# A state-space and attention block on one core: half of the state sums added on VectorE, spreads written by ScalarE

## The edit

In chunks with even numbers VectorE adds the two states (a step called `add`) and TensorE sums them with one product with the identity in place of two. All spreads leave VectorE, where each was one multiplication with a broadcast mask; ScalarE writes each as eight copies, scaled per partition by one column of the mask. The slots of most steps in the plan are given anew.

```diff
+ADDED = tuple(range(0, NCH, 2))
...
-        plan(11.5, ("A0", "turn"))
+        plan(12.0, ("A0", "turn"))
...
         plan(12.0, ("A0", "spread", 0))
...
-        plan(12.5, ("A0", "spread", 1))
+        plan(12.0, ("A0", "spread", 1))
...
-        plan(19.0, ("A2b", "attn", 1), sync=25.5)
+        plan(20.0, ("A2b", "attn", 1), sync=19.5)
...
+        plan(5.0, ("M1", "add", 0))
...
 # TensorE
-                    pe.wait_ge(s_cm.sem, s_cm.at(k, c + 1))
-                    for j in range(2):
+                    if c in ADDED:
+                        pe.wait_ge(s_ad.sem, s_ad.at(k, ADDED.index(c) + 1))
+                    else:
+                        pe.wait_ge(s_cm.sem, s_cm.at(k, c + 1))
+                    states = 1 if c in ADDED else 2
+                    for j in range(states):
                         last = nc.tensor.matmul(Y[m][:, :], ident, bx[:, c % 3, j, :], start=False,
-                                                stop=(c >= NCH - 2 and j == 1))
+                                                stop=(c >= NCH - 2 and j == states - 1))
...
 # ScalarE
+                elif (stage, name) == ("A0", "spread"):
+                    f = a[0]
+                    half, rc = divmod(f, 4)
+                    act.wait_ge(s_mixT.sem, s_mixT.at(k, 1))
+                    act.wait_ge(s_vm.sem, s_vm.at(k, f - 1))
...
+                    for d in range(8):
+                        last = nc.scalar.activation(bd[:, f % 2, :, d, :], mixT[:, 8 * rc:8 * rc + 8, :], ACT.Copy,
+                                                    scale=mask_v[:, 8 * half + d:8 * half + d + 1])
+                    last.then_inc(s_bd.sem, 1)
+                elif name == "spread":
...
+                    act.wait_ge(s_moT.sem, s_moT.at(k, s + 1))
+                    for d in range(8):
+                        last = nc.scalar.activation(bdo[:, :, d, :], moT[:, :, :], ACT.Copy, scale=mask_o[:, d:d + 1])
+                    last.then_inc(s_bdo.sem, 1)
...
 # VectorE
+                elif (stage, name) == ("M1", "add"):
+                    c = a[0]
+                    dve.wait_ge(s_cm.sem, s_cm.at(k, c + 1))
+                    nc.vector.tensor_tensor(bx[:, c % 3, 0, :], bx[:, c % 3, 0, :], bx[:, c % 3, 1, :], ALU.add).then_inc(s_ad.sem, 1)
...
+                    dve.wait_ge(s_bdo.sem, s_bdo.at(k, s))
                     nc.vector.transpose(moT[:, :, :].rearrange("p r e -> p e r"), mo[:, :, :]).then_inc(s_moT.sem, 1)
...
-                elif (stage, name) == ("A0", "spread"):
...
-                    nc.vector.tensor_tensor(bd[:, f % 2], grow(mixT[:, 8 * rc:8 * rc + 8, :], 2, 8),
-                                        grow(grow(mask_v[:, 8 * half:8 * half + 8], 1, 8), 3, H), ALU.mult).then_inc(s_bd.sem, 1)
-                elif name == "spread":
...
-                    nc.vector.tensor_tensor(bdo[:, :, :, :], grow(moT[:, :, :], 2, 8), grow(grow(mask_o, 1, 32), 3, NE),
-                                            ALU.mult).then_inc(s_bdo.sem, 1)
```

More of the change, by code:

```diff
@@ L210, in build @@
         s_dA, s_bm, s_scan, s_cm, s_nr = sig("dA", NCH), sig("bm", NCH), sig("scan", NCH), sig("cm", NCH), sig("nr", NCH)
+        s_ad = sig("ad", len(ADDED))
         s_xb, s_ga, s_y1, s_po, s_t1, s_x1, s_x1w = (sig("xb", 16), sig("ga", 16), sig("y1", 2), sig("po"),
@@ L253, in build @@
         plan(0.5, ("M1", "start"))
[L254 to L260, removed]
+        plan(0.5, ("M2", "project"))
+        plan(2.5, ("M2", "residual"), sync=16.0, gpsimd=2.0)
+        plan(3.0, ("M2", "scale"))
+        plan(3.5, ("M2", "transpose"))
@@ L261, in build @@
+        plan(5.0, ("A2a", "attn", 0), sync=3.5)
+        plan(1.5, ("A2a", "store", 0, 3))
+        plan(1.5, ("A2a", "read", 0))
         plan(6.5, ("A2a", "spread", 0))
-        plan(7.0, ("A2a", "z", 0, 0), scalar=7.5)
-        plan(8.0, ("A2a", "z", 0, 1))
+        plan(7.5, ("A2a", "z", 0, 0))
+        plan(8.0, ("A2a", "z", 0, 1), scalar=8.5)
         plan(9.5, ("A2a", "z", 0, 2))
         plan(10.5, ("A2a", "z", 0, 3))
-        plan(11.5, ("A2a", "out", 0), vector=12.0, sync=11.0)
+        plan(11.5, ("A2a", "out", 0), vector=12.5, sync=21.5)
@@ L267, in build @@
         plan(4.5, ("A0", "gates", 0))
[L268 to L277, removed]
+        plan(5.0, ("A0", "gates", 1))
+        plan(6.0, ("A0", "rank", 1))
@@ L278, in build @@
+        plan(6.0, ("A0", "rank", 2))
+        plan(10.0, ("A0", "rank", 3))
+        plan(10.5, ("A0", "rank", 4))
+        plan(10.5, ("A0", "rank", 5))
+        plan(11.5, ("A0", "rank", 6))
+        plan(12.0, ("A0", "rank", 7))
+        plan(12.0, ("A0", "top2"), scalar=10.5)
+        plan(5.5, ("A0", "values", 0))
         plan(2.5, ("A0", "keep", 0))
-        plan(6.5, ("A0", "values", 1))
+        plan(6.0, ("A0", "values", 1))
         plan(3.0, ("A0", "keep", 1))
-        plan(8.5, ("A0", "values", 2))
+        plan(6.5, ("A0", "values", 2))
@@ L282, in build @@
         plan(3.0, ("A0", "keep", 2))
-        plan(9.0, ("A0", "values", 3))
-        plan(4.0, ("A0", "keep", 3))
-        plan(11.5, ("A0", "turn"))
-        plan(6.0, ("A0", "refetch"))
+        plan(8.5, ("A0", "values", 3))
+        plan(5.5, ("A0", "keep", 3))
+        plan(12.0, ("A0", "turn"))
+        plan(7.5, ("A0", "refetch"))
         plan(12.0, ("A0", "spread", 0))
-        plan(12.5, ("A0", "mix", 0))
-        plan(9.0, ("A0", "put", 0))
-        plan(12.5, ("A0", "spread", 1))
+        plan(12.5, ("A0", "mix", 0), scalar=13.0)
@@ L291, in build @@
+        plan(11.0, ("A0", "put", 0))
+        plan(12.0, ("A0", "spread", 1))
         plan(13.0, ("A0", "mix", 1), scalar=13.5)
-        plan(9.5, ("A0", "put", 1))
+        plan(9.0, ("A0", "put", 1))
         plan(13.0, ("A0", "spread", 2))
         plan(13.5, ("A0", "mix", 2), scalar=14.0)
-        plan(7.5, ("A0", "put", 2))
-        plan(14.5, ("A0", "spread", 3))
+        plan(12.5, ("A0", "put", 2))
+        plan(13.5, ("A0", "spread", 3))
         plan(14.0, ("A0", "mix", 3), scalar=14.5)
-        plan(10.5, ("A0", "put", 3))
@@ L299, in build @@
[L299 to L302, removed]
+        plan(13.0, ("A0", "put", 3))
+        plan(14.0, ("A0", "spread", 4))
+        plan(15.0, ("A0", "mix", 4), scalar=15.5)
+        plan(30.5, ("A0", "put", 4))
+        plan(14.5, ("A0", "spread", 5))
         plan(16.0, ("A0", "mix", 5), scalar=16.5)
-        plan(14.0, ("A0", "put", 5))
-        plan(16.5, ("A0", "spread", 6))
@@ L306, in build @@
-        plan(17.0, ("A0", "mix", 6), scalar=18.0)
-        plan(18.5, ("A0", "put", 6))
+        plan(16.5, ("A0", "put", 5))
+        plan(15.5, ("A0", "spread", 6))
+        plan(17.0, ("A0", "mix", 6), scalar=17.5)
+        plan(21.5, ("A0", "put", 6))
         plan(18.5, ("A0", "spread", 7))
         plan(19.0, ("A0", "mix", 7), scalar=19.5)
[L310 to L313, removed]
@@ L314, in build @@
-        plan(19.5, ("M0", "scale"))
-        plan(20.0, ("M0", "transpose"))
-        plan(19.0, ("A2b", "attn", 1), sync=25.5)
-        plan(25.5, ("A2c", "store", 0, 0))
[L318 to L324, removed]
+        plan(28.0, ("A0", "put", 7))
@@ new lines, in build @@
+        plan(14.0, ("A0", "fetch", 0))
+        plan(31.5, ("A0", "fetch", 1))
+        plan(0.0, ("M0", "norm"))
+        plan(14.0, ("M0", "scale"))
+        plan(19.5, ("M0", "transpose"), scalar=20.0)
+        plan(20.0, ("A2b", "attn", 1), sync=19.5)
+        plan(25.5, ("A2c", "store", 0, 0))
+        plan(24.0, ("A2c", "store", 0, 1))
+        plan(30.5, ("A2c", "store", 0, 2))
+        plan(5.0, ("A2b", "store", 1, 0))
+        plan(9.5, ("A2b", "store", 1, 1))
+        plan(9.5, ("A2b", "store", 1, 2))
@@ L325, in build @@
+        plan(14.0, ("A2b", "store", 1, 3))
+        plan(18.5, ("A2b", "read", 1))
         plan(20.0, ("A2b", "spread", 1))
-        plan(21.5, ("A2b", "z", 1, 0), scalar=22.5)
-        plan(21.0, ("M0", "project", 0))
-        plan(22.5, ("A2b", "z", 1, 1), scalar=23.5)
+        plan(21.5, ("A2b", "z", 1, 0), scalar=22.0)
+        plan(20.5, ("M0", "project", 0))
+        plan(23.0, ("A2b", "z", 1, 1), scalar=23.5)
         plan(24.0, ("M0", "project", 1))
         plan(24.5, ("A2b", "z", 1, 2), scalar=25.5)
-        plan(26.0, ("A2b", "z", 1, 3))
@@ L332, in build @@
[L332 to L339, removed]
-        plan(31.5, ("M0", "log"))
-        plan(4.5, ("M1", "chunk", 0), scalar=0.5, sync=1.0)
-        plan(4.5, ("M1", "times_c", 0))
@@ L343, in build @@
[L343 to L353, removed]
@@ L354, in build @@
-        plan(12.0, ("M1", "times_c", 4))
-        plan(12.5, ("M1", "sum", 4))
-        plan(13.0, ("M1", "chunk", 5), scalar=10.5)
-        plan(14.5, ("M1", "times_c", 5))
[L358 to L363, removed]
-        plan(20.5, ("M1", "sum", 7))
-        plan(18.5, ("M1", "chunk", 8), scalar=15.0, sync=8.0)
@@ L366, in build @@
[L366 to L372, removed]
-        plan(25.5, ("M1", "sum", 10))
[L374 to L381, removed]
```

(109 more changed lines are left out.)

## The computation

```python
# block 1: selective state space, di = 256 channels, n = 16 states
def step(h, inp):
    dA_t, dBx_t, C_t = inp
    h = dA_t * h + dBx_t
    y = jnp.einsum('bdn,bn->bd', h, C_t)      # sum over the 16 states
    return (h, y)
...
y = ys.transpose(1, 0, 2) + xs * D
y = y * silu(res);  out = y @ W_out
# block 2: attention, H = 16 heads of DH = 64, E = 8 experts, the best K = 2 per head and token
w, sel = top_k(einsum('btc,hec->bthe', x, Ws), K)
mix_v = einsum('bthk,bthke->bthe', sigmoid(w), one_hot(sel, E))
v = einsum('bthe,bted->bhtd', mix_v, einsum('btc,edc->bted', x, Wv))
attn = softmax(q k^T / 8) @ v
mask_o = one_hot(top_k(einsum('btc,hec->bthe', x, Wd), K)[1], E).sum(axis=3)
res = einsum('bthe,bthd,efd->bthf', mask_o, attn, Wo).sum(axis=2)
```

## Where the time went without the edit

| | before |
|---|---|
| time, median of 3 runs | 1448.66 us (1447.98 to 1448.8) |
| profiled execution, its own time | 1452.65 us |
| profiled execution, its span | 1450.9 us |
| TensorE products busy | 1301.9 us, 90% |
| VectorE busy | 1135.1 us, 78% |
| ScalarE busy | 889.6 us, 61% |
| mean granted TensorE clock | 0.955 |
| chain of work that ended last | TensorE 73%, issue 13%, VectorE 6%, ScalarE 4%, DMA 3% |

### Profiler output for the unedited kernel

One profiled execution on the slowest core, in us unless ns is written; L12 is line 12 of the kernel. 1 busy time (PEld: TensorE's weight loads), 2 busy tenths in 40 slices (PEclk: granted clock), 3 DMA queues, 4 the chain that ended last, 5 costly groups with the idle time before them and its releaser, 6 DMA issues.

```text
span 1450.9 us, 25040 instructions
## 1 busy us (share of the span) xinstructions
PE 1301.9 (90%) x8203; PEld 951.2 (66%) x8203; DVE 1135.1 (78%) x1395; ACT 889.6 (61%) x2158; POOL 22.5 (2%) x20
## 2 busy tenths in 40 slices
PE   2665689999999999999999999999999999999894
PEld 1221257667776787668767777667776776788674
DVE  3499988989989998899978998799889987643220
ACT  2534327775777667765776567766786675656451
POOL 0000000000000000000000000000000000000000
PEclk9978769999999999999999999999999999999895
DMA  3321472456755585456545585555545674365302
GB/s 84 101 97 63 130 145 84 103 138 152 149 124 131 110 179 126 113 118 150 125 95 131 124 179 119 122 139 125 145 90 127 155 152 99 76 114 106 67 19 46
DMA packets 242729, 168.64 MB, mean 116 GB/s; under 512 B 175280, under 2 KB 212384, under 8 KB 242592
## 3 DMA queue, kind: packets, MB, share of 16 engines
q1 hardware_dynamic: 242592, 166.92, 49.6%
HBM read 120.21 MB, written 46.68 MB: 115 GB/s over the span
## 4 chain that ended last, share of the span: by engine, by line
PE 73%; issue 13%; DVE 6%; ACT 4%; DMA 3%; SPq 1%; POOL 0%; DVEq 0%; ACTq 0%; POOLq 0%
PE O L745 13%; PE Y L636 12%; PE S L721 9%; PE Q L710 8%; PE PT L731 7%; PE X L677 7%; PE X L687 5%; PE X L696 4%; DMA mixed_rows<-V 2%; PE X L669 2%; PE X L615 1%; PE X L660 1%; DVE nmax L1210 1%; ACT Pm L920 1%; DVE bx L1094 1%
## 5 line engine op out<-in xcount | busy, mean ns | idle before, releaser
L920 ACT ACTIVATE Pm<-S,nmax 128x256 f32<-128x256 f32 x512 | 238.0, 474 | 218.8 <-DVE nmax L1210 218.3
L1087 DVE TENSOR_TENSOR_SCAN bx<-dA,bx 128x1024 f32<-128x1024 f32 x128 | 293.3, 2292 | 13.5 <-DVE bx L1083 0.5
L1210 DVE TENSOR_REDUCE nmax<-S 128x2 f32<-128x512 f32 x256 | 170.9, 682 | 161.7 <-PE S L721 155.0
L636 PE MATMUL Y<-bx,cst 128*128 128x512 f32 x512 | 259.9, 637 | 27.7 <-DVE bx L1094 27.7
L745 PEld LDWEIGHTS O<-v,PTs 128*128 128x128 f32 x2048 | 255.2, 193 | 27.6 <-issue 23.4
L745 PE MATMUL O<-v,PTs 128*128 128x64 f32 x2048 | 263.5, 272 | 0.0
L636 PEld LDWEIGHTS Y<-bx,cst 128*128 128x128 f32 x512 | 94.8, 200 | 137.0 <-issue 94.5
L859 ACT ACTIVATE dA<-dt,a_neg 128x510 f32<-128x510 f32 x256 | 168.9, 717 | 23.5 <-DVE bx L1087 20.2
L731 PE MATMUL PT<-cst,Pm 128*128 128x128 f32 x1024 | 161.4, 280 | 19.1 <-ACT PTs L927 13.7
L731 PEld LDWEIGHTS PT<-cst,Pm 128*128 128x128 f32 x1024 | 116.4, 143 | 92.1 <-issue 85.8
L927 ACT ACTIVATE PTs<-PT 128x512 f32<-128x512 f32 x256 | 154.2, 602 | 19.8 <-PE PT L731 19.4
(11 more groups left out here) (125 smaller groups left out, 1325.8 us busy)
## 6 DMA issues: line engine op xcount, KB each, us to landing
Bb<-bc_rows SPq DMA_DIRECT2D x64, 512.0 KB, 4.8
Cb<-bc_rows SPq DMA_DIRECT2D x64, 512.0 KB, 5.9
mixed_rows<-V SPq DMA_DIRECT2D x64, 256.0 KB, 5.4
v<-mixed_rows SPq DMA_DIRECT2D x64, 256.0 KB, 5.5
attn_rows<-attn SPq DMA_DIRECT2D x64, 256.0 KB, 2.5
A2b<-attn_rows SPq DMA_DIRECT2D x64, 256.0 KB, 6.0
proj_rows<-V SPq DMA_DIRECT2D x32, 256.0 KB, 2.1
P<-proj_rows SPq DMA_DIRECT2D x32, 256.0 KB, 7.5
```

Source lines behind the costliest of these rows:

```text
L636: last = nc.tensor.matmul(Y[m][:, :], ident, bx[:, c % 3, j, :], start=False, stop=(c >= NCH - 2 and j == 1))
L920: last = nc.scalar.activation(Pm[:, i % 2, it, :], S[i % 2][:, it * L:(it + 1) * L], ACT.Exp, bias=nmax[:, i % 2, it:it + 1], accum_out=ls ...
L1087: nc.vector.tensor_tensor_scan(flat, dA[:, c % 2].rearrange("p j s t -> p (j s t)"), flat, 0.0, ALU.mult, ALU.add).then_inc(s_scan.sem, 1)
L1210: nc.vector.tensor_reduce(nmax[:, i % 2, :], S[i % 2][:, :].rearrange("p (i j) -> p i j", i=2), AX.X, ALU.max, negate=True).then_inc(s_mx. ...
```

## Measured

Change in run time: +0.66%.

| | before | after |
|---|---|---|
| time, median | 1448.73 us (4 runs) | 1459.81 us (4 runs, 1457.16 to 1461.0) |
| ratio to before | | 1.0066, 95% interval 1.0034 to 1.0098 |
| profiled execution, its own time and span | 1452.65, 1450.9 us | 1457.16, 1455.3 us |
| TensorE products busy | 1301.9 us | 1262.2 us |
| VectorE busy | 1135.1 us | 1069.9 us |

A forecast was written before the change was run, and what follows sets the result against it. TensorE was taken to set the pace in the six middle bodies (busy 281.0 of 290 us). 1448.7 - 46 for removed products + 16 for delays in ScalarE's queue gave about 1419 us, range 1400 to 1437.

The forecast's parts named there:

- the sum: Whole kernel: 1448.7 us, less 46 for products removed over six bodies, plus 16 given back through ScalarE's queue, about 1419 us.
- The removed products: TensorE, middle bodies: 16 of 64 matmul records per pair go, at 0.48 us each; 7.7 us per pair, 46 over six bodies.
- VectorE lighter by 9 us a pair: VectorE, per pair: loses 14.3 us of spreads, gains 4.9 us of adds, so gets lighter by 9 us.
- stays off the limit: VectorE, middle bodies: busy 257.4 of 290 us before and lighter by 9 us, so it would not set the pace.
- ScalarE gains 20 us a pair: ScalarE, per pair: 64 copies of 128 columns and 16 of 256 add some 13 + 7 us on about 110.
- The model row: ScalarE: profiled copies of 128 columns, in sequence 3.2/16 = 0.20 us each, taken as the price of the new copies.
- 2 to 3 us of each body given back: ScalarE's in-order queue: first spreads sit ahead of the copy of turned probabilities TensorE needs; about 16 us in six bodies.
- together nearly nothing: Start, where VectorE is the limit: first pair's eight adds cost 5 us, second body gains 4 us by its spreads leaving.
- The way to the other side: ScalarE: scaled copies cost 0.45 us instead of 0.2, lose 10 us a body, kernel ends at 1465 us; slower given 0.08.

## Looking back

### Why the prediction was wrong

**The cause of the measured outcome**, a loss of 0.7% in place of a gain, is one that the sum did not hold at all: where the start of the hardware loop lies in TensorE's code. The program is a sequence of bodies, each at work on several pairs of sequences at once; bodies 3 to 6 run in the loop, so that it returns three times. TensorE's code comes in packets of 16 KB. The change takes 96 TensorE instructions out of the code ahead of the loop, and with that, by the records of TensorE's instructions, the loop starts close to the end of a packet. At each of the three returns of the loop TensorE then gets one packet, runs two register instructions and stands still for some 3 us until a second packet has come. It stands 4.6 to 5.2 us instead of 1.6 to 1.9 and goes on at half clock (granted 0.50, for some 5 to 7 us). With 96 idle instructions put back ahead of the loop, and nothing else altered, the changed kernel fell from 1459.81 to 1444.62 us, from 1.0066 to 0.9984 of before, and its pauses to 1.9 to 2.2 us. The kernel before, with its loop moved to the corresponding place and its work unaltered, rose to 1466.77 us, 1.0146 of before. Without a loop in either, the changed kernel is 7.5 us faster (1431.57 against 1439.12).

The terms of the forecast, one by one:

**The removed products.** The sum took 7.7 us per pair off TensorE for products that VectorE's adds replace. The records of this line fell from 259.9 to 202.1 us over the kernel, 7.2 us in each of eight pairs. Right.

**VectorE lighter by 9 us a pair**, since more leaves it in spreads than comes in adds. 1135.1 to 1069.9 us is 8.2 per pair. Right. It was said that VectorE "stays off the limit" by its busy time; the row maxima that feed ScalarE and TensorE stand in the same queue. With the adds alone put into the kernel before, spreads and plan as they were, the kernel took 1504.22 us. The long pauses at the returns are in that time too; bodies without one became 2.5 to 4.1 us longer.

**ScalarE gains 20 us a pair** by writing the spreads. It gained (1073.9 - 889.6)/8 = 23. The model row, an unscaled copy of 128 columns from PSUM, occupied 0.20 us; a copy scaled by a column of the mask occupies 0.31. For such a copy the Trainium skill (ScalarE: Activation LUTs, What ACT_TABLE_LOAD costs) gives 186 ns and 0.833 ns per column, some 93 ns more for a scale read per partition, and an overlap of 93 ns with its neighbour: for 128 columns an estimate of 293 ns. The trace agrees within 5%, and that page would have been the better model.

**2 to 3 us of each body given back**, because the spreads stand in ScalarE's queue ahead of copies that TensorE needs. With the loop written out in both kernels, TensorE's idle time grows from 2.5 to 5.3 us a body, by waits for the copies of turned probabilities and mixed values, most of them with a spread ahead in ScalarE's queue. Right in cause and size. Bodies 2 to 7 together take 935.4 and 912.0 us there, a gain of 23 us, where the sum had 30.

**The start, put at "together nearly nothing"**, the first pair's adds against spreads that leave VectorE. Body 2 began 4.8 us later (3.8 without the loop); the first 16 scans of the kernel now take 99.2 us instead of 96.4. A small miss.

**The last attention body** was not in the sum. It has no state work, so the removed products save nothing there and VectorE is nearly free, but the spreads still sit on ScalarE: it took 8.5 us more (136.0 against 127.5 without the loop), and with the eight mixing spreads of that pair alone back on VectorE 6.2 us of that came back.

So the step that failed is the sum "1448.7 - 46 + 16": it multiplied the gain of one body by six as if nothing but the body's work set its length, put the start at nearly nothing and left the last body out. It is out by 41 us, a gain of 30 against a loss of 11. The loop is the largest part: with it the change loses 11 us, without it it gains 7.5, a difference of 19 us, of which 15 came back when the loop alone was moved (12 by the ratios, which are the safer comparison of two sets of runs). The rest would have made the forecast wrong even without a loop: the middle bodies gained 23 us instead of 30, and the start and the last attention body gave back 12 of these (3.8 and 8.5).

The way to the other side that was named, copies of 0.45 us that lose 10 us a body and end at 1465 us, was not what happened: the copies are in the trace at 0.31 us, and bodies without a return became shorter by 3.4 to 4.6 us. That its 1465 us lies near the measured 1459.81 is chance.

What stays open: what the adds, the moved spreads and the new plan are worth each for itself, since no run moved the spreads or changed the plan alone. Nor is it known how near the end of a packet the loop's start has to be: only two places were run, one 96 instructions from the other.

### What to carry to other kernels

A change of a few instructions ahead of a hardware loop also moves the loop in the engine's code, and here that was worth 12 to 15 us, more than the 7.5 us of the change itself. Before judging a change of half a per cent in a kernel with a loop, compare the pauses put down to issue at the returns, or write the loop out and compare there. Price work that is moved to another engine by what stands behind it in that engine's queue, and separately for the first and last bodies, where another engine is the idle one.

### What the runs showed of the hardware

- A return of a loop costs TensorE 1.6 to 2.2 us of standing when it goes on after one 16 KB packet of code (6 returns) and 4.4 to 5.3 us when it goes on only after a second (12 returns), in the six kernels with a loop. The jump itself takes 3.3 to 3.9 us in all 18, of which the products still under way hide a part, against 0.08 us where the loop ends and it is not taken. Between the two register instructions behind it and the first weight load lie 0.05 us in the 6 and 2.7 to 3.3 us in the 12. VectorE stood 2.1 us at the same return in both the kernel before and the changed one.
- After a pause of 5.2 us TensorE was granted 0.50, 1.2 GHz, for some 7 us; eight products took 1.81 instead of 1.00 us there. After the pause of 1.8 us at the first return of the kernel before it kept 1.00; at its second return, with a pause of 1.6 us, the clock of 762 to 766 us was 0.69.
- The granted clock also fell in the last attention body without any pause of that length: to 0.81 over 23 us in which TensorE was busy 21.5 us (loop written out, all spreads on ScalarE). With the last pair's mixing spreads on VectorE it was 1.00 there.
